# All 32 attention tiles in one pipeline, with the MLP and the routing of each group of tiles between them

**Profiler page.** One profiled execution on the slowest core, in us unless ns is written; L12 is line 12 of the kernel. 1 busy time (PEld: TensorE's weight loads), 2 busy tenths in 40 slices (PEclk: granted clock), 3 DMA queues, 4 the chain that ended last, 5 costly groups with the idle time before them and its releaser, 6 DMA issues.

```text
span 1162.7 us, 20193 instructions
## 1 busy us (share of the span) xinstructions
PE 1054.4 (91%) x6191; PEld 741.6 (64%) x6191; DVE 859.6 (74%) x2866; ACT 626.0 (54%) x1088; POOL 512.1 (44%) x520
## 2 busy tenths in 40 slices
PE   4999998976899998969999969998989998999998
PEld 3556665653566666659988959998975444444443
DVE  5988887677888886688864435888786998878643
ACT  3546664533456654535544424544527766766775
POOL 0000000000577777007777777777727777770000
PEclk8999999978899999979999989999979999999999
DMA  9999200000011112316656766766654545364331
GB/s 270 316 285 321 112 1 1 1 1 1 32 49 53 53 52 75 81 56 202 222 190 207 225 197 194 219 209 188 208 162 160 203 174 182 120 213 164 134 147 48
DMA packets 105327, 166.49 MB, mean 143 GB/s; under 512 B 13279, under 2 KB 63975, under 8 KB 100585
## 3 DMA queue, kind: packets, MB, share of 16 engines
q1 hardware_dynamic: 88718, 131.67, 34.5%
q0 software_dynamic: 16512, 33.59, 9.9%
HBM read 95.73 MB, written 69.47 MB: 142 GB/s over the span
## 4 chain that ended last, share of the span: by engine, by line
PE 65%; DVE 22%; issue 4%; ACT 4%; POOL 2%; DMA 2%; SPq 0%; POOLq 0%; DVEq 0%; ACTq 0%
PE PS L2004 8%; PE PS L2023 6%; PE PS L744 6%; PE PS L734 5%; PE PS L1848 5%; PE PS L1838 4%; PE PS L1831 4%; PE PS L1815 4%; PE PS L1810 4%; PE PS L1996 3%; PE PS L2013 3%; POOL sb_Y L994 2%; PE PS L1823 2%; PE PS L1908 2%; PE PS L1901 2%
## 5 line engine op out<-in xcount | busy, mean ns | idle before, releaser
L975 POOL DMA_INDIRECT sorted_rows<-sb_XR,sb_POS x256 | 249.8, 976 | 435.9 <-PE PS L1823 297.7
L994 POOL DMA_INDIRECT sb_Y<-sorted_out,sb_POS x256 | 259.9, 1015 | 101.7 <-issue 64.9
L744 PE MATMUL PS<-sb_A,sb_RT 128*128 128x512 f32 x256 | 133.8, 607 | 8.8 <-DVE sb_A L560 8.5
L2004 PE MATMUL PS<-sb_WGU,sb_A 128*128 x768 | 134.0, 318 | 0.0
L1707 DVE TENSOR_TENSOR sb_A<-PS,sb_A 128x512 f32<-128x512 f32 x96 | 66.4, 691 | 75.5 <-PE PS L2023 74.7
L560 DVE SCALAR_TENSOR_TENSOR sb_A<-sb_A,sb_RW 128x512 f32<-128x512 f32 x124 | 85.0, 689 | 46.5 <-ACT sb_A L408 45.7
L2004 PEld LDWEIGHTS PS<-sb_WGU,sb_A 128*128 128x128 f32 x768 | 118.2, 194 | 0.0
L2023 PE MATMUL PS<-sb_RW,sb_A 88*128 x768 | 105.4, 281 | 14.0 <-DVE sb_A L1707 14.0
L734 PE MATMUL PS<-sb_WGU,sb_RT 128*128 128x512 f32 x224 | 116.7, 603 | 0.0
L408 ACT ACTIVATE sb_A<-sb_A 128x512 f32<-128x512 f32 x128 | 91.7, 717 | 41.4 <-DVE sb_A L560 41.2
L2023 PEld LDWEIGHTS PS<-sb_RW,sb_A 88*128 88x128 f32 x768 | 98.9, 196 | 17.5 <-issue 17.5
(11 more groups left out here) (330 smaller groups left out, 1962.3 us busy)
## 6 DMA issues: line engine op xcount, KB each, us to landing
sb_RW<-routing SPq DMA_DIRECT2D x31, 1024.0 KB, 6.9
sorted_rows<-sb_RT SPq DMA_DIRECT2D x2, 12288.0 KB, 78.7
sb_A<-sorted_rows SPq DMA_DIRECT2D x96, 256.0 KB
sorted_out<-sb_A SPq DMA_DIRECT2D x96, 256.0 KB
sb_WGU<-in_wgu SPq DMA_DIRECT2D x1, 5664.0 KB, 60.9
sorted_rows<-sb_XR,sb_POS POOLq DMA_INDIRECT x256
sb_Y<-sorted_out,sb_POS POOLq DMA_INDIRECT x256
sb_RW<-in_wd SPq DMA_DIRECT2D x1, 2816.0 KB
```

Of the source, the lines that this page charges most:

```text
L744: mm(bank(4 + g % 2), W2E[:, e, :], SX[k % 4], start=False, stop=(e == E1 - 1)).then_inc(l_y, 1)
L975: pool.indirect_dma_start(out=xs[c], in_=XR[:, t, :], in_offset=None, out_offset=bass.IndirectOffsetOnAxis(ap=POS[:, b * TOPK + k:b * TOPK ...
L994: pool.indirect_dma_start(out=GBUF[r][:, k * D:(k + 1) * D], out_offset=None, in_=ys[c], in_offset=bass.IndirectOffsetOnAxis(ap=POS[:, b * ...
L2004: ins = mm(gu_bank[i % 2][:, t, 0:1 + 2 * EI], EXT[i % 2][:, t * P:(t + 1) * P], WGU[:, e[t], :], start=True, stop=True)
```

**Old kernel.**

| What | Value |
|---|---|
| Time, median of 3 runs | 1162.38 us (1162.28 to 1166.75) |
| The profiled execution | 1164.56 us, its span 1162.7 us |
| TensorE matmul busy | 1054.4 us (91%) |
| DVE busy | 859.6 us (74%) |
| ACT busy | 626.0 us (54%) |
| POOL busy | 512.1 us (44%) |
| Chain that ended last | PE 65%, DVE 22%, ACT 4%, POOL 2%, DMA 2% |
| Mean granted TensorE clock | 0.959 of full speed |

**Computes.**

```python
def layer0_attention(Q, ctx):            # 16 heads of 64
    Qn, Kn, Vn = layernorm(Q, ln1), layernorm(ctx, ln1), layernorm(ctx, ln1)
    q, k, v = split(Qn @ wq), split(Kn @ wk), split(Vn @ wv)
    out = (l2norm(q) @ l2norm(k).T) @ v  # no softmax
    x = Q + merge(out) @ wo + bo
    return x + gelu(layernorm(x, ln2) @ w1 + b1) @ w2 + b2      # 128 -> 512 -> 128

def layer0_ffn(x):                       # 64 experts, 8 of them for each token
    s = sigmoid(x @ gate_w.T)            # best 4 of 8 groups by s + bias, then the best 8 experts
    routed = sum of rw[t, e] * mlp(x, Wg[e], Wu[e], Wd[e])      # silu(x Wg) * (x Wu) @ Wd, width 88
    return routed + mlp(x, Sg, Su, Sd)   # the shared expert, width 176

x = x + tanh(g_xattn[0]) * layer0_attention(layernorm(x), ctx)
x = x + tanh(g_ffn[0]) * layer0_ffn(layernorm(x))
x = x + tanh(g_xattn[1]) * layer1_attention(layernorm(x), ctx)  # one head, sigmoid scores
x = x + tanh(g_ffn[1]) * layer1_ffn(x)   # 16 experts, 4 of them for each token
```

**Patch.** There is one attention loop over 32 tiles. The MLP of a group runs between the products of the four tiles of the next group, through one PSUM bank, and its normalisation, routing and choice follow a few tiles later; after the loop only the MLP of the last group and parts of the routing of the last two are left. The shared expert of all eight groups runs in steps 15 to 46 of the experts of chunk 0, four steps a group; its width 176 is split as 128 and 48, so that three products replace four on the way up. Scatters of chunk 0 are issued in two halves, once eight and once sixteen tiles have been chosen, and the first 12 tiles' scatters are paced against attention of tiles 20 to 31. The functions of before that ran a chunk at a time (`attention(c)`, `ffn(c)`, `mlp(c)`) go away.

```diff
         def shared_step(c, k):
             n = k - SHARED
-            return (n // 5 + GC, n % 5) if c == 0 and 0 <= n < 5 * GC else None
+            return (n // 4, n % 4) if c == 0 and 0 <= n < 4 * (B // G) else None
+
+        def window(b):
+
+            return b // G - 1, b % G
 
...
-        SHARED = 20
-        RANKS_AT, TOTAL_AT = 10, 11
+        ROWS_AT, LOGITS_AT, CHOOSE_AT = -1, 1, 2
+        RANKS_AT, TOTAL_AT, SHARED = 12, 13, 15
+        LAST = B // G - 1
         NGR = B // G
         NIT = NGR * E1
 
...
             def scatter(c):
-                pool.wait_ge(t_rw, c + 1)
+                pool.wait_ge(t_rw, 2 * c + 1)
...
 
-                    if c and t == 2 * G:
-                        pool.wait_ge(t_rw, CHUNKS + 1)
-                    if t == 1 + 2 * G * c:
...
                     for k in range(TOPK):
-                        if c == 0:
-                            attention_pace(b + TC, k)
+                        if c == 0 and t + 20 < B:
...
+                            attention_pace(t + 20, k)
                         pool.indirect_dma_start(
                             out=xs[c], in_=XR[:, t, :], in_offset=None,
                             out_offset=bass.IndirectOffsetOnAxis(ap=POS[:, b * TOPK + k:b * TOPK + k + 1], axis=0),
-                        ).then_inc(p_sc[t % 2], 16)
+                        ).then_inc(p_sc[t // G], 16)
 
...
+            def z_out(g, b):
+                act.wait_ge(m_t, g + 1)
+                nc.scalar.activation(XT[:], bank(b), ACT.Identity, bias=VEC[:, V_LN2B:V_LN2B + 1],
+                                     scale=VEC[:, V_LN2G:V_LN2G + 1]).then_inc(m_te, 1)
+
+            def gelu(g, n, b):
+                act.wait_ge(m_h, g * 4 + (n + 1))
+                if n == 0 and g:
+                    act.wait_ge(m_o, g)
+                nc.scalar.activation((HT7 if g == LAST else HT)[:, n, :], bank(b), ACT.Gelu,
+                                     bias=VEC[:, V_B1 + n:V_B1 + n + 1]).then_inc(m_he, 1)
+
...
+            def front():
+                qk_in(0)
...
+                for b in range(B):
+                    g, r = window(b)
+                    has = g >= 0
+                    if has and r == 2:
+                        gelu(g, 0, 7)
+                    if has and r == 3:
+                        gelu(g, 2, 7)
                     out2(a_qt, a_qte, QT[b % 2], b)
+                    if b + 1 < B:
+                        q_sq(b + 1)
+                    if has and r == 1 and 1 <= g <= GC:
+                        rows_out(g - 1, 7)
+                    if b == 29:
+                        rows_out(4, 7)
+                    if has and r == 2:
+                        gelu(g, 1, 7)
+                    if has and r == 3:
+                        gelu(g, 3, 7)
                     out2(a_p, a_pe, PB, b)
-                    roots(b + 1, 0)
-                    k_sq(b + 1)
+                    if b + 1 < B:
+                        roots(b + 1, 0)
+                        k_sq(b + 1)
+                    if has and r == 1:
+                        z_out(g, 7)
+                    if b in (14, 22):
+                        scores((b - 14) // 8)
+                    if b in (18, 26):
...
+            def y(b):
+                dve.wait_ge(a_o, b + 1)
+                v.scalar_tensor_tensor(Y[:, b, :], X[:, b, :], row_stat(b, 1), PS[:, 0, 256:256 + D], ALU.mult,
+                                       ALU.add).then_inc(a_oe, 1)
+                dve.wait_ge(a_oe, b + 1)
+                v.scalar_tensor_tensor(Y[:, b, :], Y[:, b, :], NMR[b // TC][:, one(b % TC)], ROWS[:, R_BO:R_BO + D], ALU.add,
+                                       ALU.add).then_inc(a_y, 1)
+                dve.wait_ge(a_y, b + 2)
+                bn(Y, BS, ([b % G], [b]))
+
...
+            def z2(g):
+                if g:
+                    dve.wait_ge(m_t, g)
+                for t in range(G):
+                    ins = v.tensor_scalar(ZT[:, t * D:(t + 1) * D], Y[:, g * G + t, :], mean[:, one(t)],
+                                          rstd[:, one(t)], ALU.subtract, ALU.mult)
+                ins.then_inc(m_z, 1)
+
+            def x_slot(g):
+                return 2 * G if g in (GC, LAST) else G
+
+            def x2(g, b):
+                dve.wait_ge(m_o, g + 1)
+                S.step(v.tensor_tensor(Y[:, tiles(g), :], t3(bank(b)), Y[:, tiles(g), :], ALU.add))
+                S.step(v.tensor_tensor(Y[:, tiles(g), :], Y[:, tiles(g), :],
+                                       ROWS[:, R_B2:R_B2 + D].unsqueeze(1).to_broadcast([P, G, D]), ALU.add))
+                v.scalar_tensor_tensor(X[:, tiles(g), :], Y[:, tiles(g), :], TG[:, 0:1], X[:, tiles(g), :], ALU.mult,
+                                       ALU.add).then_inc(m_x, 1)
+                dve.wait_ge(m_x, g + 2)
+                bn(X, BS, ([x_slot(g) + t for t in range(G)], [g * G + t for t in range(G)]))
+
+            def routed_z(g):
+                if g >= GC:
+                    dve.wait_ge(p_sc[g - GC], 16 * TOPK * G)
+                for t in range(G):
+                    i = x_slot(g) + t
+                    ins = v.tensor_scalar(XR[:, g % GC * G + t, :], X[:, g * G + t, :], mean[:, one(i)],
+                                          rstd[:, one(i)], ALU.subtract, ALU.mult)
+                ins.then_inc(r_z, 1)
+
...
+            def front():
+                z(0)
...
+                for b in range(B):
+                    g, r = window(b)
+                    has = g >= 0
...
+                        dve.wait_ge(ld_x[1], 32)
+                    if 6 <= b < 14:
+                        for i in (2 * b - 12, 2 * b - 11):
+                            ins = input_stats(TC + i, i)
+                        S.done(ins)
+                    if b:
...
+                    if b + 1 < B:
+                        query_squares(b + 1)
+                    if has and r == 1:
+                        S.wait()
+                        z2(g)
+                    if b in (15, 23):
+                        choose(0, (b - 15) // 8, range(0, 3))
+                    if b in (16, 24):
+                        choose(0, (b - 16) // 8, range(3, 6))
+                    if b in (17, 25):
+                        choose(0, (b - 17) // 8, range(6, 9))
+                    if b == 19:
+                        counts_a(0)
+                        positions_of(0)
+                    if b == 20:
+                        rows_of_positions(0, 0, 2 * G)
+                    if b == 27:
+                        counts_b(0, 0)
+                        counts_b(0, 1)
+                    if b == 28:
+                        positions_of(1, 1)
+                        positions_of(1, 2)
+                        rows_of_positions(0, 2 * G, TC)
+                    if b == 29:
+                        table_of_both(0, 0)
+                        table_of_both(0, 1)
+                    if b == 30:
+                        chosen_scores(0)
+                    if b + 1 < B:
+                        queries(b + 1)
+                        dve.wait_ge(a_p, b + 1)
+                        vn(b + 1)
+                        key_squares(b + 1)
+                    if has and r == 0:
+                        tile_stats(slice(0, 3 * G if b == 28 else 2 * G if 1 <= g <= GC else G))
+                        S.wait()
+                        if 1 <= g <= GC:
+                            routed_z(g - 1)
+                        if b == 28:
+                            routed_z(4)
+                    if b == 29:
+                        routed_z(5)
+                    if b == 27:
+                        positions_of(1, 0)
+                    if has and r == 3:
+                        x2(g, 7)
+                    if b + 1 < B:
+                        keys(b + 1)
+                    if b < 2:
+                        stats_of(slice((b + 2) * G, (b + 3) * G))
+                    if b == 2:
+                        attention_stats(0, slice(2 * G, TC))
+                    if b == 10:
+                        attention_stats(1, slice(0, 2 * G))
+                    if b == 14:
+                        attention_stats(1, slice(2 * G, TC))
+                y(B - 1)
                 tile_stats(slice(0, 2 * G))
...
-                if c == 0:
-                    shared_h(0)
-                    shared_h(1)
-                    attention(c + 1, True)
-                    shared_x(0)
-                    choose(c, 1, range(0, 2))
-                    shared_x(1)
-                    choose(c, 1, range(2, 5))
-                    shared_h(2)
-                    shared_h(3)
-                    choose(c, 1, range(5, 7))
-                    shared_x(2)
-                    choose(c, 1, range(7, 9))
-                    shared_x(3)
-
...
+                S.wait()
+                z2(LAST)
+                routed_z(6)
+                choose(1, 0, range(0, 4))
+                x2(LAST, 5)
+                tile_stats(slice(2 * G, 3 * G))
```

(212 more changed lines are left out.)

723 lines of the change are left out of this document (201 added, 522 removed).

**Estimate beforehand.** TensorE was taken to bound the attention loop, but not the two stretches after the loops, 161 us, which the change removes. 1162 - 161 + 72 + 14 + 35 + 18 - 11 = 1129 us, 1104 to 1154 in 8 cases of 10.

**Effect.** Change in run time: +3.5%.

The changed kernel takes 1203.56 us (1198.14 to 1209.98) where the one before takes 1162.33: a ratio of 1.0352, 95% interval 1.0325 to 1.0379. It is slower, and by more than the forecast gain. The profiled execution, the fastest of the four (1198.14 us), has a span of 1196.3 us, so the profile holds 33.6 of the 41.2 us.

The account below looks back on a forecast made before the run.

Parts of the forecast that it names:

- not 40: Start of the experts: 40 us earlier than in the kernel before.
- 15 for the shared expert: First expert chunk: shared expert of four more groups, 4.8 us each less one saved 512-wide product for the others, adds 15 us.
- 3 for the last routing: First expert chunk: the last routing lengthens it by 3 us.
- 11 of idle time: Before the second expert chunk: TensorE's 11 idle us go, since its scatter starts earlier against a longer chunk.
- about 13 us a tile: Merged attention loop: tiles average about 13 us, against 10.35 us before; DVE expected to be slower in the later tiles.
- not 72: Attention loop: seven groups' MLP, transposes and logits add about 10 us of TensorE each, 72 us in all.
- 14 us of stalls: Later tiles of the loop: DVE expected to be the slower engine, charged as 14 us.
- The way it was said to become slow: Loop: DVE's small steps hold TensorE in every tile, 14.5 us a tile, kernel 1175 us; chance of slower 0.08.
- 35 us stay behind the loop: Between loop and experts: the last group's MLP, choice and positions remain, 35 us, estimated from 62 us before.

**Why the prediction was wrong.**

The forecast was 1129 us, faster by 33; the kernel took 1203.56 us, a ratio of 1.0352 to the kernel before. In the profiles the experts start 20.8 us earlier, not 40; the first expert chunk is 58.6 us longer, where the forecast's terms (15 for the shared expert, 3 for the last routing, less 11 of idle time) make 7; and what follows is 4.2 us shorter.

**The main cause of the slowdown is the shared expert's new packing in the first expert chunk.** Its width of 176 is now split as 128 and 48 rows, and on the way down TensorE alternates products of 128 and of 48 rows. Each change between the two kept the next product's weights from loading under the running one: products started 0.41 us apart, against 0.22 us with the old split of 88 and 88. Behind this run of slow products the granted clock fell from 1.00 to 0.51 of 2.4 GHz in six of the eight groups, for 3.3 us in a typical one, which slowed the experts' products too. With 128 rows in both products and nothing else changed, the kernel took 1181.04 us (ratio 1.0124), the clock stayed at 1.00 in these groups, and the first expert chunk went from 230.6 to 206.9 us. With the 128-row products first and the 48-row ones after them, one change instead of seven, it took 1184.34 us (1.0171), with the clock at 1.00 too. Where the clock did not fall, a steady group with the alternation and the wait took 19.0 us: of the 3.05 us between 17.51 us (128 rows throughout) and 20.56 us, about half is the products themselves and half the clock. Why the clock falls behind these products is not shown. The Trainium skill, TensorEngine Tiling (Array Packing), Key Properties, says "Changing tiling mode (not just tile) drains the TensorE"; the 0.41 against 0.22 us agree with that, if 48 rows and 128 rows are two such modes and 88 and 128 rows one, since the experts' change from 128 to 88 rows left no such gap; it gives no price.

Point by point:

- *The loop, with the MLP in it, is bound by TensorE and in part by DVE, at about 13 us a tile.* Right in the total, in part by luck. It ran at 12.95 us a tile and ended at 451.8 us, where the forecast's terms put it at 448. But the added TensorE work was about 58 us (TensorE busy 378.8 us in the loop, against 321 before for as many tiles) and not 72, and TensorE idled 35.7 us, where the forecast charged 14 us of stalls on top of the 10 that were in its time per tile; the two errors cancel. Of that idle time the profile puts 17.3 us down to DVE and 11.5 to ScalarE. The way it was said to become slow, DVE's small steps at 14.5 us a tile, did not happen.
- *35 us stay behind the loop.* Too small: 50.5 us. The estimate was made from the MLP, choice and position steps and left out the queue of scatters. Its second half, 64 scatters, could start only at 409.3 us, when the positions of the second eight tiles were there, and at mostly 0.96 us and 0.30 us of issue for each one it kept POOL busy until 498 us; the experts start when its last rows have landed and been loaded. DVE stood behind it too: it waited 17.7 us for rows of which the last had been issued near 456 us, while a load of 2.8 MB that starts at 452.6 us kept the DMA engines busy. With that load held back and 28 of the last 32 scatters left out, the stretch shrank by 16.8 us, to 33.7, near the forecast size. The load and the queue were not tried apart. An estimate from the trace: DVE finished the last choice at 495.4 us and the shortened kernel started its experts 1.6 us after the same step, so with only the queue taken away they would have started near 497 us instead of 502.3. With only the load held back they would not have started earlier at all, since POOL's last scatter leaves no sooner.
- *The shared expert of four more groups costs 15 us by today's products.* This is the step that failed most: the term of 15 us came out as 48 us, 17 of work, 23.7 for the row changes with the clock, and 7.4 for a wait (next point). The count of products was right, the price was not: they were priced as products of equal row counts. From the traces, a group's extra time over four steps of the experts without shared work, at 2.97 us each, is 4.8 us with 128 rows throughout and the wait hidden (16.64 us a group); eight of them, 38 us, less the 21 us that four groups cost before, are the 17 us that stand against the forecast's 15. As built a group took 20.56 us, 3.9 us more in each of the steady ones.
- *A wait in each group was not foreseen.* The third step leaves ScalarE two operations and DVE one before the fourth can start, and TensorE waited 1.03 us in a steady group. Issuing the way down after the transposes of its step took nearly all of the wait away; with 128 rows as well, the kernel took 1174.7 us and the first expert chunk 199.5 us. The wait by itself did not lower the clock: with it in place and 128 rows, the clock was 1.00.
- *TensorE's 11 idle us before the second chunk go.* Wrong, by about 9 us. The wait before the first transposes of that chunk was 8.0 us before and 6.3 us after, although the scatters had left POOL near 671 us, some 56 us before that wait began. The trace shows what remains: the first rows of the second chunk are issued on SyncE behind the last stores of the first. Before, SyncE stood 2.0 us between the last store (688.1 us) and the next transfer, which waited for the scatters (the last left POOL at 688.3 us); after, 0.2 us. Only these 2 us were the scatters' to give back. From the issue of those rows (690.9 before, 728.6 after) to TensorE's first transposes it is 4.2 and 4.3 us.

Of the 58.6 us by which the first chunk grew, 23.7 us are the row changes with the clock that they cost, 7.4 us more the wait, and 17 us the added work. About 10 us are left; the last routing and the choice of experts, which now fall among the first shared groups, and the slower start at half clock are candidates, and they were not separated.

The two causes, the shared expert's way down and the queues ahead of the experts, add up. With the row counts equal, the wait hidden, the load held back and the scatters left out, the kernel took 1157.43 us, a ratio of 0.9928, where the single effects summed to 0.994. But that kernel skips 28 scatters that the experts need. With all scatters, and the row counts and the wait mended, it took 1174.7 us, a ratio of 1.0074: no run shows a complete kernel in which the merged loop is a gain.

**What to carry to other kernels.**

Cutting a contraction in unequal parts to save a product can cost more than the product, as 128 and 48 rows did here and 128 and 88 did not: price each product from a row with the same neighbours, and where such row counts must differ, put equal ones side by side or fill up with zeros. When a stage is pulled forward, list every queue that feeds the next stage, not only the engines that were on the chain; here the scatters had been hidden under a longer loop. After an overlap is added, look at the granted clock around each new run of slow products, because the loss spreads to what follows.

**What the runs showed of the hardware.**

- Eight products of 128 columns took 1.79 us with equal rows (88 and 88), 2.02 us with 128 and 128 after a wait, 2.21 us with one change of row count, and 3.37 to 3.52 us with seven changes at full or nearly full clock. The changes were between 128 and 48 rows; in the same trace a change from 128 to 88 rows left the weights loading 0.15 us ahead of their product.
- In six of eight groups the granted clock fell from 1.00 to 0.51 while the records showed TensorE busy without a break: in a typical one it had idled 1.03 us before the fall and then run the alternating products for 2.6 us. With the idle time cut to 0.16 us it still fell in four of eight. The full 1.03 us before products of equal rows was followed by 1.00 in all eight.
- A scatter of one tile's rows, one of eight for each tile, took POOL 0.96 us and 0.30 us of issue. From issue to landing it took 2.2 us in the median for those issued from 475 us on, and 8.4 us, up to 13.1, for those between 451 and 475 us, beside the 2.8 MB load.
